# A fused attention and ternary FFN kernel: weight quantisation in pairs of steps, split float32r scores, and other load and gather orders

### Which function is being tuned?

```python
def attention(Q, K, V):                      # per batch; Q = layernorm(x), K = V = ctx
    s = einsum('bdn,bdm->bnm', Q, K) / sqrt(dk)     # dk = 128, n and m run over 512
    return einsum('bvn,bnm->bvm', V, sigmoid(s))

def ternary_quant(w, g=64):                  # bf16, groups of 64 along a row
    scale = clip(mean(abs(w_g)), 1e-8)
    return clip(round(w_g / scale), -1, 1) * scale

x = x + attention(layernorm(x), ctx, ctx)
gate, up = split(layernorm(x) @ ternary_quant(w_gate_up).T)
h = silu(gate) * up
x = x + rms_norm(h) @ ternary_quant(w_proj).T
```

### What does the change do?

Two weight steps now share a buffer of 2048 columns, and each VectorE pass of the quantisation goes over both. There are three such pair buffers instead of four single ones, and four landing tiles for weights instead of two. x is loaded four batches deep, and each slot of SyncE issues the context's load first. The scales' rows are sent by SyncE's queue, two slots later, instead of ScalarE's. For the batches 3 to 8 the normalised x and the context are each split into a rounded float32r part and a rest, the first by ScalarE (`high_parts`) and the second by VectorE (`low_parts`), and each score product becomes three float32r products that accumulate. The steps and passes are spread otherwise: group sums begin in slot 1 and 20 steps are summed by slot 15. In the first FFN block the last two chunks' squares are added by GpSimd directly. The loads of w_proj, the transposes and the casts are moved to fit.

```diff
-    STEPS_OF_SLOT = {2: (0,), 3: (1, 2), 4: (3,), 5: (4, 5), 6: (6,), 7: (7,), 8: (8, 9), 9: (10,), 10: (11,),
-                     11: (12, 13), 12: (14,), 13: (15,), 14: (16,), 15: (17, 18), 16: (19,)}
-    STEP_OF_CHUNK = {1: 20, 4: 21, 6: 22, 9: 23}
-    MAGNITUDES_AT = {2: 21, 5: 22, 7: 23}
-    CASTS_AT = {6: (0, 1), 8: (2, 3), 9: (4, 5), 10: (6,), 11: (7,), 14: (8, 9, 10), 15: (11, 12, 13, 14, 15)}
-    PASSES_OF_SLOT = (0, 0, 0, 6, 14, 23, 31, 40, 48, 57, 65, 72, 79, 86, 94, 102, 107)
-    PASSES_OF_CHUNK = (109, 112, 114, 117, 119, 122, 125, 128, 130, 133, 136, 138, 141, 144)
+    SPLIT = (3, 4, 5, 6, 7, 8)
+    STEPS_OF_SLOT = {1: (0,), 2: (1, 2), 3: (3, 4), 4: (5,), 5: (6,), 6: (7,), 7: (8, 9), 9: (10, 11), 10: (12, 13),
+                     11: (14,), 12: (15,), 13: (16,), 14: (17,), 15: (18, 19)}
+    TURNS_AT = {2: (1, 2), 3: (3, 4), 4: (5,), 5: (6,), 6: (7, 8), 7: (9,), 8: (10,), 9: (11, 12), 10: (13,), 11: (14,),
+                12: (15,), 13: (16,), 14: (17, 18), 15: (19, 20), 16: (21,), 17: (22,), 18: (23,)}
+    STEP_OF_CHUNK = {0: 20, 2: 21, 4: 22, 6: 23}
+    MAGNITUDES_AT = {2: 22, 4: 23}
+    CASTS_AT = {6: (0,), 8: (1, 2), 9: (3, 4), 10: (5,), 11: (6,), 12: (7,), 14: (8, 9), 15: (10, 11, 12, 13, 14, 15)}
+    PASSES_OF_SLOT = (0, 0, 0, 3, 7, 10, 13, 16, 20, 25, 30, 34, 37, 41, 45, 50, 52)
+    PASSES_OF_CHUNK = (53, 55, 56, 58, 59, 61, 62, 64, 65, 67, 68, 70, 71, 72)
...
-        w_in = [sb(f"w_in{i}", [P, W_COLS], BF16) for i in range(2)]
-        w_abs = [sb(f"w_abs{i}", [P, W_COLS], BF16) for i in range(4)]
-        w_scale = [sb(f"w_scale{i}", [P, W_COLS], BF16) for i in range(4)]
+        w_in = [sb(f"w_in{i}", [P, W_COLS], BF16) for i in range(4)]
+        w_abs = [sb(f"w_abs{i}", [P, 2, W_COLS], BF16) for i in range(3)]
+        w_scale = [sb(f"w_scale{i}", [P, 2, W_COLS], BF16) for i in range(3)]
...
+            q_hi, q_lo, k_hi, k_lo = ([sb(f"{name}{i}", [P, D], F32R, phase1) for i in range(2)]
+                                      for name in ("q_hi", "q_lo", "k_hi", "k_lo"))
...
+            def load_x(b):
+                wait(sp, var_ready, b - 3)
+                sp.dma_start(row(X1, b), batch(x, b)).then_inc(x_in[b % 4], 16)
...
+            def gather_scales(n):
+
+                sp.wait_ge(wscale_ready, n + 1)
+                sp.dma_start(group_scales[2 * n:2 * n + 2, :], scale_of(n)[0:P:GROUP, :]).then_inc(gathered[n % 8], 16)
...
-                load_x(b, b % 2)
-                for n in STEPS_OF_SLOT[b]:
+                load_ctx(b, b % 2)
+                if b + 2 <= LAST:
+                    load_x(b + 2)
+                for n in TURNS_AT[b]:
                     turn(n)
-                load_ctx(b, b % 2)
+                for n in STEPS_OF_SLOT.get(b - 2, ()):
+                    if n < GU_STEPS:
+                        gather_scales(n)
...
-                    for c in range(HC):
+                    for n in range(TURNS_AT[LAST + 3][-1] + 1, STEPS):
+                        load_w(n)
+                    for c in range(HC - 2):
                         square_sum(c)
-                    pool.wait_ge(sq_summed[0], 16 * (HC // 2))
-                    pool.wait_ge(sq_summed[1], 16 * (HC // 2))
+                    pool.wait_ge(sq_summed[0], 16 * (HC // 2 - 1))
+                    pool.wait_ge(sq_summed[1], 16 * (HC // 2 - 1))
                     nc.gpsimd.tensor_tensor(sq_acc[:, :], sq_acc[:, :], sq_sums[1][:, :], ALU.add).then_inc(sq_joined, 1)
+                    for p in range(2):
+                        pool.wait_ge(sq_joined, p + 1)
+                        pool.wait_ge(sq_ready, HC - 1 + p)
+                        nc.gpsimd.tensor_tensor(sq_acc[:, :], sq_acc[:, :], silu[p][:, :], ALU.add).then_inc(sq_joined, 1)
...
+            def high_parts(b):
+
+                act.wait_ge(ctx_in[b % 2], 16 * (b // 2 + 1))
+                act.wait_ge(qk_done, b * 2 - 2)
+                nc.scalar.activation(k_hi[b % 2][:, :], C[b % 2][:, :], ACT.Copy).then_inc(high_ready, 1)
+                act.wait_ge(q_ready, b + 1)
+                nc.scalar.activation(q_hi[b % 2][:, :], normed[b % 2][:, :], ACT.Copy).then_inc(high_ready, 1)
...
-            def gather_scales(n):
-
-                if n < GU_STEPS:
-                    act.wait_ge(wscale_ready, n + 1)
-                    act.dma_start(group_scales[2 * n:2 * n + 2, :],
-                                  w_scale[buffer_of(n)][0:P:GROUP, :]).then_inc(gathered[n % 4], 16)
...
+            def low_parts(b):
+                made = SPLIT.index(b) * 2
+                dve.wait_ge(high_ready, made + 1)
+                nc.vector.tensor_tensor(k_lo[b % 2][:, :], C[b % 2][:, :], k_hi[b % 2][:, :].bitcast(F32),
+                                        ALU.subtract).then_inc(low_ready, 1)
+                dve.wait_ge(high_ready, made + 2)
+                nc.vector.tensor_tensor(q_lo[b % 2][:, :], normed[b % 2][:, :], q_hi[b % 2][:, :].bitcast(F32),
+                                        ALU.subtract).then_inc(low_ready, 1)
...
+            def q_floor(m):
+                dve.wait_ge(wscale_ready, 2 * m + 2)
+                if m < GU_PAIRS:
+                    for n in (2 * m, 2 * m + 1):
+                        dve.wait_ge(gathered[n % 8], 16 * (n // 8 + 1))
+                nc.vector.tensor_scalar(flat(w_scale, m), flat(w_scale, m), BF16_1E8, None, ALU.max).then_inc(w_step, 1)
+
+            def q_minus(m):
+                wait(dve, w_quant, m)
+                dve.wait_ge(w_step, passed(m, 1))
+                nc.vector.tensor_tensor(w_diff[:, :], flat(w_scale, m), flat(w_abs, m), ALU.subtract).then_inc(w_step, 1)
+
...
-                    ln1_stats(b + 2, p, 16 * (b // 2 + 2))
-                quantise(min(at + 1, end), min(at + 2, end))
+                    ln1_stats(b + 2)
+                if b + 1 in SPLIT:
+                    low_parts(b + 1)
...
+                if i == 0 and b in SPLIT:
+                    pe.wait_ge(low_ready, SPLIT.index(b) * 2 + 2)
                 wait(pe, sig_ready, b * 2 + i - 1)
                 for r in range(2):
                     n = slice((2 * i + r) * P, (2 * i + r + 1) * P)
-                    last = nc.tensor.matmul(pair[i][:, r, :], normed[p][:, n], C[p][:, :], start=True, stop=True)
+                    if b in SPLIT:
+                        nc.tensor.matmul(pair[i][:, r, :], q_hi[p][:, n], k_hi[p][:, :], start=True, stop=False)
+                        nc.tensor.matmul(pair[i][:, r, :], q_hi[p][:, n], k_lo[p][:, :], start=False, stop=False)
+                        last = nc.tensor.matmul(pair[i][:, r, :], q_lo[p][:, n], k_hi[p][:, :], start=False, stop=True)
+                    else:
+                        last = nc.tensor.matmul(pair[i][:, r, :], normed[p][:, n], C[p][:, :], start=True, stop=True)
                 last.then_inc(qk_done, 1)
...
-                            pe.wait_ge(w_quant, j * PER_J + cc + 1)
+                            pe.wait_ge(w_quant, (j * PER_J + cc) // 2 + 1)
...
-                            pe.wait_ge(sq_joined, 1)
+                            pe.wait_ge(sq_joined, 3)
```

More of the change, by code:

```diff
@@ L104, in xattn_ffn @@
         row_up = sb("row_up", [P, GU_STEPS], F32)
-        w_diff = sb("w_diff", [P, W_COLS], BF16)
+        w_diff = sb("w_diff", [P, 2 * W_COLS], BF16)
         ident = sb("ident", [P, P], F32)
@@ L145, in xattn_ffn @@
         sq_sums = [sq_acc, normed[1]]
-        x_in = [sem(f"x_in{i}") for i in range(2)]
+        x_in = [sem(f"x_in{i}") for i in range(4)]
+        high_ready, low_ready = sem("high_ready"), sem("low_ready")
         ctx_in = [sem(f"ctx_in{i}") for i in range(2)]
-        w_in_landed = [sem(f"w_in_landed{i}") for i in range(2)]
-        w_turned = [sem(f"w_turned{i}") for i in range(2)]
+        w_in_landed = [sem(f"w_in_landed{i}") for i in range(4)]
+        w_turned = [sem(f"w_turned{i}") for i in range(4)]
         out_done = sem("out_done")
@@ L160, in xattn_ffn @@
         group_mean_made = sem("group_mean_made")
-        gathered = [sem(f"gathered{i}") for i in range(4)]
+        gathered = [sem(f"gathered{i}") for i in range(8)]
         scales_turned, row_scaled, row_step = sem("scales_turned"), sem("row_scaled"), sem("row_step")
@@ L189, in xattn_ffn, with turned, turned_pair, abs_of @@
         STEPS = GU_STEPS + WP_STEPS
+        GU_PAIRS = GU_STEPS // 2
         ATTENTION_STEPS = 20
         Q_OPS = 5
-        def turned(n):
+        LOADED = 4
+        def turned(n, count=1):
             if n < GU_STEPS:
[L196 to L209, removed]
+                return WT[:, 2 * n:2 * (n + count), :].rearrange("p a n -> p (a n)")
+            return wp[:, n - GU_STEPS:n - GU_STEPS + count, :].rearrange("p a n -> p (a n)")
+        def turned_pair(m):
+            return turned(2 * m, 2)
+        def abs_of(n):
+            return w_abs[n // 2 % 3][:, n % 2, :]
+        def scale_of(n):
+            return w_scale[n // 2 % 3][:, n % 2, :]
+        def flat(buffers, m):
```

(139 more changed lines are left out.)

27 lines of the change are left out of this document (2 added, 25 removed).

### What does the profiler show before the change?

The page is one execution under the profiler, slowest core; times in us unless marked ns, Lnnn a source line. Parts: engine busy times, 40 slices in busy tenths (PEclk is TensorE's granted clock), DMA queues, the critical chain, the costliest instruction groups (busy, mean ns, idle before and its releaser), DMA issues.

```text
span 473.1 us, 6459 instructions
## 1 busy us (share of the span) xinstructions
PE 466.7 (99%) x1946; PEld 214.6 (45%) x1946; DVE 319.8 (68%) x498; ACT 194.8 (41%) x276; POOL 148.4 (31%) x150
## 2 busy tenths in 40 slices
PE   8999999999999999999999999999999999999997
PEld 3444444444444444444444444444444444444443
DVE  4358998989887887342989950299895118888511
ACT  3576666677656886412333310143431003333100
POOL 3222231244312222332556440065544003334200
PEclk9999999999999999999999999999999999999999
DMA  7985869669973443242110111111011110000011
GB/s 185 221 169 111 188 146 184 137 142 151 146 120 73 77 77 67 46 102 77 23 22 0 22 22 46 44 22 22 0 22 22 44 44 2 0 0 0 0 46 44
DMA packets 57203, 33.93 MB, mean 72 GB/s; under 512 B 43968, under 2 KB 48064, under 8 KB 57184
## 3 DMA queue, kind: packets, MB, share of 16 engines
q1 hardware_dynamic: 49440, 23.14, 20.4%
q0 software_dynamic: 7680, 10.49, 14.1%
q10 hardware_dynamic: 64, 0.07, 0.0%
HBM read 20.97 MB, written 4.19 MB: 53 GB/s over the span
## 4 chain that ended last, share of the span: by engine, by line
PE 58%; ACT 1%; DMA 1%; DVE 0%; POOL 0%; issue 0%; POOLq 0%; ACTq 0%
PE pair L853 35%; PE acc L874 22%; PE w_bank L886 1%; DMA normed<-silu 1%; ACT WpT L416 0%; ACT h_hi L480 0%; DVE h L720 0%; POOL sq_acc L359 0%; ACT silu L482 0%; DVE X L753 0%; ACT silu L472 0%; POOLq L358 0%; ACTq L479 0%
## 5 line engine op out<-in xcount | busy, mean ns | idle before, releaser
L853 PE MATMUL pair<-x2T,WT 128*128 128x512 f16 (+1 forms) x1024 | 222.3, 379 | 0.0
L853 PEld LDWEIGHTS pair<-x2T,WT 128*128 (+1 forms) x1024 | 100.2, 98 | 120.8 <-issue 0.2
L346 POOL TENSOR_TENSOR sq_acc<-sq_acc,silu 128x512 f32<-128x512 f32 x48 | 61.9, 1291 | 135.8 <-ACT silu L482 135.8
L735 DVE SCALAR_TENSOR_TENSOR h_lo<-h,row_down,h_hi 128x512 f32 (+1 forms) x64 | 98.5, 1540 | 6.6 <-ACT h_hi L480 1.6
L874 PE MATMUL acc<-WpT,h_lo 128*128 128x512 bf16 x256 | 97.0, 379 | 0.0
L874 PE MATMUL acc<-WpT,h_hi 128*128 128x512 bf16 x256 | 97.0, 379 | 0.0
L482 ACT ACTIVATE silu<-h 128x512 f32<-128x512 f32 x64 | 40.1, 626 | 91.3 <-DVE h L720 91.3
L472 ACT ACTIVATE silu<-pair 128x512 f32<-128x512 f32 x64 | 37.6, 588 | 72.7 <-PE pair L853 71.4
L796 PE MATMUL acc<-scores,VT 128*128 128x512 f32 x128 | 57.6, 593 | 0.4 <-DVE X L534 0.4
L779 PE MATMUL pair<-C,normed 128*128 128x512 f32 x128 | 57.7, 593 | 0.1
L720 DVE TENSOR_TENSOR h<-silu,pair 128x512 f32<-128x512 f32 x64 | 43.8, 684 | 20.5 <-ACT silu L472 7.4
(11 more groups left out here) (65 smaller groups left out, 324.8 us busy)
## 6 DMA issues: line engine op xcount, KB each, us to landing
X<-x SPq DMA_DIRECT2D x16, 256.0 KB, 3.1
C<-ctx SPq DMA_DIRECT2D x16, 256.0 KB, 3.0
w_in<-w_gate_up POOLq DMA_DIRECT2D x16, 256.0 KB, 4.7
out<-X SPq DMA_DIRECT2D x16, 256.0 KB, 2.0
w_in<-w_proj POOLq DMA_DIRECT2D x8, 256.0 KB, 4.9
sq_acc<-silu POOLq DMA_DIRECT2D x8, 256.0 KB, 3.3
normed<-silu POOLq DMA_DIRECT2D x8, 256.0 KB, 3.3
WT<-w_in SPq DMA_TRANSPOSE x16, 3.2
```

The costliest lines, as they stand in the source:

```text
L346: nc.gpsimd.tensor_tensor(sq_acc[:, :], sq_acc[:, :], silu[cc % 2][:, :], ALU.add).then_inc(acc_ready, 1)
L735: nc.vector.scalar_tensor_tensor(row(h_lo, c), h[p][:, :], column(row_down, c), row(h_hi, c), ALU.mult, ALU.subtract).then_inc(hl_ready, 1)
L853: last = nc.tensor.matmul(pair[p][:, side, :], w[:, k * P:(k + 1) * P], rows, start=(k == 0 and part == 0), stop=(k == KD - 1 and part == 1))
```

### What were the times without the change?

| | |
|---|---|
| median of 3 runs | 475.6 us (475.49 to 476.32) |
| profiled execution | 474.93 us, span 473.1 us |
| TensorE (PE) busy | 466.7 us, 99% of the span |
| VectorE (DVE) busy | 319.8 us, 68% |
| ScalarE (ACT) busy | 194.8 us, 41% |
| GpSimd (POOL) busy | 148.4 us, 31% |
| granted TensorE clock | 0.999 of full speed |
| moved by DMA | 33.93 MB, mean 72 GB/s |

### Did it help?

Run time went down by 0.9%.

The kernel after the change takes 471.82 us (median of 4 runs, 471.65 to 472.03), beside 475.96 us for the kernel before on the same chip. The ratio is 0.991, with a 95% interval of 0.9891 to 0.9929. The time lies in the range that was given, 2.5 us above the point.

The account below looks back on a forecast made before the run. TensorE, busy all the time from 40 to 100 us, was taken to bound the kernel where the change acts. The sum was 475.6 - 6.0 - 1.1 + 0.8 = 469.3 us, with a range of 466.5 to 474.5 us.

Parts of the forecast that it names:

- The main cause: Score products of batches 3 to 8: splitting each into three float32r products takes work from an always busy TensorE, saving 6.0 us.
- The size of the split: Batches 3 to 8: three float32r products take 0.65 us against 0.90 us, saving 0.25 us each, 6.0 us over 24.
- The squares: Sum of the last squares: coming earlier, it gives back at most the 1.1 us that TensorE waits for it.
- The losses: Slot 4, the tightest with four pair passes: 0.8 us allowed for late operands and loads in a busier DMA stretch.
- The rest of the machinery: Work on VectorE, ScalarE and the queues: ends nothing now, only has to keep up; pairs save about 1 us per two steps.
- The strongest way to the other side: Split score products: float32r takes 0.45 us, 24 products add 10.8 us, kernel about 486 us; slower by over 0.2%: chance 0.15.

### Why was the prediction right, and where its terms were off?

**The main cause held.** The change was forecast to pay through the split score products on a TensorE that is never idle. The measured gain is 4.1 us (475.96 to 471.82 us), and its main cause is that these products take 3.99 us less of TensorE in the six split batches. With the split taken out and all else kept, the kernel took 477.67 us, beside 475.58 us for the kernel before on that chip, and its trace needs the 3.99 us again. In the traces before and after the change the whole difference is accounted for: 3.99 us from the split and 1.3 us from the squares, less 2.05 us lost before batch 3, is the 3.3 us by which the span is shorter.

**The size of the split was off.** The prediction took 0.90 us for a float32 product and 0.217 us for each of the three float32r ones, and so 6.0 us in 24 products. It was 4.0 us. The 57.7 us of busy time of 64 float32 products contain the tail of each batch, which the next work overlaps; from the first product of a batch to what follows it is 3.43 us, or 0.86 us per product. That is 1.0 us of the 24 products. And twelve float32r products take 2.84 us, 0.237 us each, where a float16 one takes 0.217 us, which is 1.4 us. Per batch the gain is 0.59 us, and the first product also follows the transposes 0.08 us sooner, 0.66 us in all. So a float32r product does stream nearly like a two-byte one, as assumed, but over 72 of them the 9% that it is slower weighed more than the old product's price, which was read from the wrong number. The Trainium skill, "TensorE: Matmul & The Clock Gate", Part 1, gives for back-to-back products of 512 columns 215.7 ns from start to start at 2.4 GHz; the float16 products here agree, the float32r ones are about 9% above.

**The squares paid a little more than was forecast.** At most 1.1 us was put down, the whole wait of TensorE; the traces give 1.3 us, as the wait also broke the overlap of one product with the next. With the squares summed the old way the kernel took 474.63 us, or 473.5 us in the executions at full clock, and after the start of batch 3 its trace is 1.3 us longer.

**The losses were looked for in the wrong place.** The prediction allowed 0.8 us for late operands and for loads in a busier DMA stretch, and named slot 4 (the slot of a batch is the part of attention in which its scores are computed), where VectorE is fullest. There TensorE waited for nothing. The 2.05 us that were lost lie before batch 3, in the profiled execution. One wait in slot 1 for the first magnitudes is 1.21 us of idle time and costs 1.4 us from start to start: the group sum of step 0 now stands in slot 1, and its weights' DMA transpose landed 5.4 us after its issue. With two weight loads held back until it had landed, it took 3.2 us and the wait in slot 1 was gone, but then step 2 came late and the kernel took 477.52 us. With the first sum a slot later the wait moved to slot 2, with 1.32 us, and the kernel took 471.29 us. So the early DMA traffic, and the order of work that hangs on it, costs over 1 us wherever the first sums stand in these three forms. The other 0.7 us of the 2.05 us come from how late the first score products start (6.62 us for 6.05 us). That differs between executions with the same code ahead of them, 5.75 and 6.24 us in two others, and is not put down to the change.

**The clock had no term.** When the kernel after was run again, TensorE waited 2.16 us in slot 1 instead of 1.21 us, and behind it the granted clock was 0.52 from 16 to 18 us; eight records that take 3.60 us took 5.07 us. That execution took 473.74 us, the first profiled one 471.65 us. The mean granted clock is on record for every execution of that run: 1.000 in the three at 471.55 to 472.06 us, 0.996 in those at 473.74 and 474.5 us, 0.992 in the one at 475.97 us and 0.753 in the one at 611.64 us. So the scatter goes with the clock; that a wait in slot 1 brought it down each time fits the one trace but is not shown. The range of 466.5 to 474.5 us held the four executions of the result, all at full clock, and two of the seven repeated ones lay above it.

**The rest of the machinery kept up, as forecast, and was needed.** With the split alone put into the kernel before, it took 482.42 us: VectorE was busy 29.00 of 30 us from 40 to 70 us, and TensorE waited 4.0 us for residuals. The rest of the change gains nothing by itself (477.67 us with all but the split), but it makes the room in which the split pays. How much of that room is due to the pairs, how much to the passes' new places and how much to the other moves was not tried. **The strongest way to the other side**, a float32r product no faster than a float32 record of 0.45 us, did not come: it takes 0.237 us.

### What carries over to other kernels?

Where TensorE is never idle, price a product by the distance between starts in the timeline and not by its group's busy time, which counts tails that overlap; a wait is priced the same way, as 1.07 us of idle time cost 1.3 us here. Ask which engines a cheaper form of the product loads: here two VectorE subtractions and two ScalarE copies per batch turned a gain of 4.0 us into a loss of 6.8 us (475.58 to 482.42 us) until the rest had been rebuilt, part of it through a later sum of the squares and a fall of the clock behind that. When work is moved to the very start of a kernel, add up what the DMA queues carry there, since a wait of 2 us on TensorE can also bring its clock down. And before two medians are compared, sort the executions by their mean granted clock: the kernel with the old sum of the squares has 473.5 us in one half of its executions and 475.6 us in the other, and its median of 474.63 us describes neither.

### What did the runs show of the hardware?

- Three float32r products of 128x512 that accumulate take 0.71 us (2.84 us for twelve), and one float32 product 0.86 us. The trace shows the float32 one as two records and each float32r one as a single record, of type f32.
- The granted clock fell to one half (1.2 GHz) behind waits of TensorE of 2.08, 2.16 and 2.29 us in slot 1, and not behind those of 1.21 and 1.32 us; it also fell behind the wait of 2.45 us at the squares' sum, in the kernel before with the split alone, and within one of 5.8 us with the loads held back. In slot 1 it was back at 1.00 between 19.5 and 21 us. The fall cost 1.7 us in each of the three: from the group sum to the next transposes 5.56 or 5.57 us for 3.88 us. The Trainium skill, "TensorE: Matmul & The Clock Gate", section "What's actually happening", tells that the array's clock is halved when the engine has been idle and restored by work, which agrees.
- The same section of the Trainium skill, "TensorE: Matmul & The Clock Gate", says that the moment at which the clock rises at a kernel's start differs between runs of one kernel. That would fit the start of the first score products (5.75 to 6.62 us): the rows give a granted clock of 1.00 there, but float16 products of 512 columns start 0.42 us apart in the first 3 us and 0.22 us apart later, and just ahead of the score products they are 0.43 us apart in the kernel after and 0.28 us with the first sum a slot later.
- A DMA transpose of 256 KB of weights took 5.2 to 6.4 us from issue to use in five traces with two weight loads beside it, and 3.2 us in the one without them.
- A wait of TensorE of 1.07 us delayed the next start by 1.23 us, since products that follow each other start 0.22 us apart with records 0.38 us long.
